# Another order of the routing work in the last attention step of an attention and expert kernel

**Profile.** The page is one execution under the profiler, slowest core; times in us unless marked ns, Lnnn a source line. Parts: engine busy times, 40 slices in busy tenths (PEclk is TensorE's granted clock), DMA queues, the critical chain, the costliest instruction groups (busy, mean ns, idle before and its releaser), DMA issues. The chain is left out here.

```text
span 519.9 us, 11732 instructions
## 1 busy us (share of the span) xinstructions
PE 450.3 (87%) x4092; PEld 384.9 (74%) x4092; DVE 380.8 (73%) x942; ACT 280.7 (54%) x574; POOL 245.5 (47%) x276
## 2 busy tenths in 40 slices
PE   4978778887999999999768988689997998999993
PEld 3645755765878687877657977579997998888883
DVE  5779786897878888869575567867663577756886
ACT  4658175374484848665483447536564655644330
POOL 4929164536134243402155737205773276607771
PEclk9988897898899999999985999989998999999996
DMA  8375433136564562735222216416996688855543
GB/s 268 99 254 141 117 90 107 27 105 189 176 189 149 177 197 63 222 118 148 52 62 91 94 45 208 153 40 216 287 282 216 176 271 257 264 175 178 183 148 112
DMA packets 60206, 82.48 MB, mean 159 GB/s; under 512 B 10188, under 2 KB 41141, under 8 KB 60149
## 3 DMA queue, kind: packets, MB, share of 16 engines
q1 hardware_dynamic: 54005, 64.94, 40.6%
q0 software_dynamic: 6144, 16.79, 10.0%
HBM read 32.75 MB, written 35.97 MB: 132 GB/s over the span
## 5 line engine op out<-in xcount | busy, mean ns | idle before, releaser
L772 POOL TENSOR_TENSOR p_lo<-pf,p_hi 128x512 bf16<-128x512 f32 (+1 forms) x24 | 28.8, 1200 | 88.2 <-ACT pf L1081 88.2
L2207 PE MATMUL ps_g<-wt,xt_hi 128*128 x312 | 66.2, 295 | 2.1 <-issue 1.2
L1075 ACT ACTIVATE p_hi<-ps_sc 128x512 f16<-128x512 f32 (+1 forms) x80 | 48.8, 610 | 35.5 <-PE ps_sc L1457 28.4
L1208 DVE TENSOR_REDUCE mx<-ps_mx 128x6 f32<-128x462 f32 (+1 forms) x96 | 53.4, 578 | 12.1 <-PE ps_mx L1426 12.1
L772 DVE TENSOR_TENSOR p_lo<-pf,p_hi 128x512 bf16<-128x512 f32 (+1 forms) x56 | 47.2, 842 | 17.2 <-ACT pf L1081 16.9
L2207 PEld LDWEIGHTS ps_g<-wt,xt_hi 128*128 128x128 f32 x312 | 51.6, 192 | 2.6 <-issue 2.6
L1081 ACT ACTIVATE pf<-ps_sc 128x512 f32<-128x512 f32 (+1 forms) x80 | 49.1, 614 | 2.7 <-POOL p_lo L772 2.7
L1426 PE MATMUL ps_mx<-kmax,q_hi 128*128 128x308 f32 (+2 forms) x128 | 49.1, 442 | 0.0
L2207 PE MATMUL ps_g<-wt,xt_lo 128*128 x156 | 44.3, 284 | 0.0
L1791 POOL DMA_INDIRECT raw<-outs_by_slot,region x32 | 30.6, 955 | 28.9 <-DMA outs_by_slot<-yp 16.1
L2007 DVE TENSOR_TENSOR xt_lo<-ps_r,xt_hi 128x512 fp32r<-128x512 f32 (+1 forms) x40 | 27.0, 678 | 22.5 <-ACT xt_hi L1802 22.1
(11 more groups left out here) (237 smaller groups left out, 1465.8 us busy)
## 6 DMA issues: line engine op xcount, KB each, us to landing
rows_by_slot<-raw SPq DMA_DIRECT2D x8, 1280.0 KB, 5.8
region<-rows_by_slot SPq DMA_DIRECT2D x38, 256.0 KB, 3.4
outs_by_slot<-yp SPq DMA_DIRECT2D x38, 256.0 KB, 3.2
qpair<-q_hi SPq DMA_DIRECT2D x128, 64.0 KB, 2.0
x_res<-x_d SPq DMA_DIRECT2D x8, 512.0 KB, 5.8
qpair<-q_lo SPq DMA_DIRECT2D x64, 64.0 KB, 2.0
out_d<-x_res SPq DMA_DIRECT2D x7, 512.0 KB, 3.6
k_blocks<-region SPq DMA_DIRECT2D x3, 616.0 KB, 3.1
```

The lines of the kernel that those rows point to most:

```text
L772: engine.tensor_tensor(p_lo[0:rows, j], pf[0:rows, j % NPF], p_hi[0:rows, j], ALU.subtract).then_inc(done, 1)
L1075: nc.scalar.activation(p_hi[0:rows, j], ps_sc[j % 2][0:rows], ACT.Exp)
L1208: v_.tensor_reduce(mx[:, i, h0:h1], ps_mx[n % 2][:, 0:(h1 - h0) * KEYS].rearrange("p (h k) -> p h k", k=KEYS), AX.X, ALU.max).then_inc(mx_ ...
L2207: last = mm_(ps_g[b][:, t * 2 * DE:(t + 1) * 2 * DE], x[:, b, t, k], wt[:, bass.ds(e, 1), w + k].rearrange("p o d -> p (o d)"), start=(j = ...
```

**Starting point.**

- time, median of 3 runs: 519.91 us (517.5 to 523.18)
- the profiled execution's own time: 521.68 us
- its span: 519.9 us
- granted TensorE clock, mean: 0.943
- TensorE matmul busy: 450.3 us (87%)
- VectorE busy: 380.8 us (73%)
- ScalarE busy: 280.7 us (54%)
- GpSimd busy: 245.5 us (47%)

**Reference program.**

```python
x = x + xattn(layernorm(x), ctx, ctx, mask, wq, bq, wk, bk, wv, bv, wo, bo)   # 16 heads, 77 keys, softmax
x = x + ffn(layernorm(x), ...)

def ffn(x):                                                     # x: (4, 1024, 256)
    shared_out = (silu(x @ shared_gate) * (x @ shared_up)) @ shared_down
    router_probs = softmax(x @ router)                          # 8 experts
    topk_probs, topk_idx = top_k(router_probs, 2)
    coef = sum(one_hot(topk_idx, 8) * topk_probs[..., None], axis=2)
    expert_out = (silu(x @ gate_e) * (x @ up_e)) @ down_e       # for each expert e
    return sum_e coef[:, e] * expert_out[e] + shared_out
```

**Modification.** In step 7 alone:
- the rows of group 5 are normalised at score tile 2 instead of 4, the logits of group 4 are multiplied and taken at tile 5 instead of 6, and the logits of group 5 are taken on VectorE behind the tile loop;
- the last lowest-index search of the second expert stands at tile 6 instead of tile 1, the rank product at tile 8 instead of 3, its reading and counting at tile 8 instead of 4, the starts at tile 9 instead of 5;
- location and positions of chunk 0 move from tiles 6 and 7 to behind the second and the third `heads`, and the sums of group 6 behind the first;
- the split of the shared network's weights moves out of the tile loop: the high parts behind it on ScalarE, the low parts from GpSimd to VectorE, one before and one behind the four `heads`;
- GpSimd takes the low parts of tiles 0, 3 and 6 instead of 0, 2 and 4.

The changed last hunk keeps the place of `maxima_transposed` in steps 0 to 5 and moves it from behind the fourth to behind the second tile's value products in step 6, ahead of the last step.

```diff
--- before.py
+++ after.py
@@ -744,19 +744,18 @@
         MEASURED_AT = {(2, 4): 0, (3, 4): 1, (4, 4): 2, (5, 4): 3, (6, 4): 4, (6, 7): 5, (7, 8): 6}
         SUMMED_AT = {(2, 7): 0, (3, 7): 1, (4, 7): 2, (5, 7): 3, (6, 5): 4, (6, 8): 5, (7, 9): 6}
         NORM_AT = {2: (0,), 3: (1,), 4: (2,), 5: (3,), 6: (4, 5)}
-        ROWS_AT = {(3, 0): 0, (4, 0): 1, (5, 0): 2, (6, 0): 3, (7, 0): 4, (7, 4): 5}
+        ROWS_AT = {(3, 0): 0, (4, 0): 1, (5, 0): 2, (6, 0): 3, (7, 0): 4, (7, 2): 5}
         TURN_AT = {(3, 4): 0, (4, 4): 1, (5, 4): 2, (6, 4): 3, (7, 3): 4, (7, 7): 5}
         COPY_AT = {(3, 5): 0, (4, 5): 1, (5, 5): 2, (6, 5): 3, (7, 4): 4, (7, 8): 5}
-        LOGITS_AT = {(3, 7): 0, (4, 7): 1, (5, 7): 2, (6, 7): 3, (7, 6): 4, (7, 9): 5}
-        TAKEN_AT = {(3, 8): 0, (4, 8): 1, (5, 8): 2, (6, 8): 3, (7, 6): 4, (7, 9): 5}
-        FIRST_AT, SECOND_AT, PLACED_AT, RANKS_AT = (7, 0), (7, 1), (7, 3), (7, 4)
-        STARTED_AT, LOCATED_AT, POSITIONS_AT = (7, 5), (7, 6), (7, 7)
-        SPLIT_AT = {(7, 2): 0, (7, 3): 1}
+        LOGITS_AT = {(3, 7): 0, (4, 7): 1, (5, 7): 2, (6, 7): 3, (7, 5): 4, (7, 9): 5}
+        TAKEN_AT = {(3, 8): 0, (4, 8): 1, (5, 8): 2, (6, 8): 3, (7, 5): 4}
+        FIRST_AT, SECOND_AT, CHOSEN_AT, PLACED_AT, RANKS_AT, STARTED_AT = (7, 0), (7, 1), (7, 6), (7, 8), (7, 8), (7, 9)
+        NSPLIT = 2
 
 
         def by_pool(g):
 
-            return (0, 2, 4) if g == NG - 1 else (1, 4, 7)
+            return (0, 3, 6) if g == NG - 1 else (1, 4, 7)
 
         def low_part(g, j):
 
@@ -1000,8 +999,6 @@
                     keep_last_values()
                 for g in NORM_AT.get(step, ()):
                     routing.norm(pool, g)
-            for n in SPLIT_AT.values():
-                weights_low(pool, both, n, both.w_low_ready)
 
 
         def scalar(act):
@@ -1144,14 +1141,14 @@
                     if (g, j) in COPY_AT:
                         for k in range(2):
                             routing.rows_copied(act, COPY_AT[g, j], k, ps_t[k])
-                    if (g, j) in SPLIT_AT:
-                        act.wait_ge(mt_filled, NG)
-                        act.wait_ge(xb_ready, NT)
-                        weights_high(nc, act, both, SPLIT_AT[g, j])
                 if g == 3:
                     act.wait_ge(routing.tri_in, 16)
                     copy(routing.tri, routing.tri_f).then_inc(routing.tri_ready, 1)
                 if g == NG - 1:
+                    act.wait_ge(mt_filled, NG)
+                    act.wait_ge(xb_ready, NT)
+                    for n in range(NSPLIT):
+                        weights_high(nc, act, both, n)
                     routing.exps(act, 0)
                 if rows_next or g == NG - 1:
                     rows_high(min(g + 2, NG))
@@ -1317,28 +1314,36 @@
                         routing.logits_taken(dve, TAKEN_AT[g, j], ps_t[0])
                     if (g, j) == SECOND_AT:
                         routing.second(dve, 0)
+                    if (g, j) == CHOSEN_AT:
                         routing.chosen_both(dve, 0)
                     if (g, j) == RANKS_AT:
                         routing.ranked(dve, 0, ps_mx[0])
                         routing.counted(dve, 0)
                     if (g, j) == STARTED_AT:
                         routing.started(dve, 0)
-                    if (g, j) == LOCATED_AT:
-                        routing.located(dve, 0)
-                    if (g, j) == POSITIONS_AT:
-                        routing.positions(dve, 0)
                     if (g, j) in MEASURED_AT:
                         x = MEASURED_AT[g, j]
                         dve.wait_ge(x1_ready, TG * (x + 1))
                         routing.measured(dve, x)
-                    if (g, j) in SUMMED_AT:
+                    if (g, j) in SUMMED_AT and g < NG - 1:
                         routing.summed(dve, SUMMED_AT[g, j])
                 if scores_next:
                     maxima_parts(g + 1, 1 - u)
+                if g == NG - 1:
+                    routing.logits_taken(dve, 5, ps_t[0])
+                    weights_low(dve, both, 0, both.w_low_ready)
                 for t in range(TG):
                     heads(g, u, t)
                     if (rows_next or g == NG - 1) and t < 2:
                         rows_low(min(g + 2, NG), t)
+                    if g == NG - 1 and t == 0:
+                        routing.summed(dve, 6)
+                    if g == NG - 1 and t == 1:
+                        routing.located(dve, 0)
+                    if g == NG - 1 and t == 2:
+                        routing.positions(dve, 0)
+                if g == NG - 1:
+                    weights_low(dve, both, 1, both.w_low_ready)
                 if project_next:
                     mask_keys(dve, g + 2, mask_ready)
 
@@ -1594,7 +1599,7 @@
                     pe.wait_ge(x1_ready, TG * g)
                 for t in range(TG):
                     values(g, t)
-                    if t == TG - 1 and scores_next:
+                    if t == (TG - 1 if rows_next else 1) and scores_next:
                         if rows_next:
 
                             pe.wait_ge(xt_lo_ready, 2 * g + 6)
```

**After the run.** The edit cost 0.91% of the run time.

| | before | after |
|---|---|---|
| median of 20 runs | 518.25 us (514.3 to 525.66) | 524.81 us (518.4 to 527.18) |
| ratio, with 95% interval | | 1.0091 (1.0058 to 1.0124) |
| the profiled execution's own time | 521.68 us | 523.07 us |
| its span | 519.9 us | 521.3 us |
| granted TensorE clock, mean | 0.943 | 0.946 |

The ratio leaves out disturbed executions, the medians do not; by the ratio the change costs 0.91% of 518.25 us, 4.7 us. No engine's busy time rose by more than 0.5 us (VectorE 380.8 to 381.0, ScalarE 280.7 to 281.2). What moved is order.

A forecast was written before the change was run, and what follows sets the result against it. ScalarE's exponentials pace the score loop; behind it, norms queued after late scatter sends hold ScalarE's rows and then TensorE. Against the time before, -7.5 us for the loop and +8.6 for the late norms gave 521 us, range 515 to 526.

The forecast's parts named there:

- The score loop starts the value products 7.5 us earlier, 6.3 from the loop and 1.2 ahead of it: Last attention step: value products start at about 277.5 instead of 285.07, through a shorter loop and earlier transposed maxima.
- The waits of 2.56, 2.30 and 1.20 us that were named: TensorE's waits before the rank product, before group 5's transposes and ahead of the first score tile were all to go.
- The positions come 9.5 us after the first value product, the first send at about 287: Positions, computed behind the third head division, are known at about 287; GpSimd's first send follows, 10 us later than 277.35.
- The rows of group 6 take back nearly the whole gain: Group 6's norm, behind six sends, is ready at about 296.4; ScalarE ran its rows at 297.10 before, holding the gain.
- The train of sends: On GpSimd, 12 more sends between the norms of groups 6 and 7: some 15 us, then 2 us for the norm.
- The rows of group 7 come 2.6 us late: Group 7's norm is ready at about 313.3 against 310.70 before, making group 6's logits and TensorE 2.6 us later.
- 1.5 us of that is absorbed: Of TensorE's 2.6 us delay at the logits of group 6, small waits were to absorb 1.5 us.
- The other side: 513 us, if the rows do not hold ScalarE: If positions end by 281 or TensorE has enough other work, the loop's gain stays whole: 513 us.
- The chances: Whole kernel: 0.2 for faster by over 1%, 0.63 for within 1%, 0.17 for slower by over 1%.

**Why the prediction held, and where its terms were off.**

The prediction was 521 us, 515 to 526, against 519.91 before: no gain, because a faster attention step would be held up behind it. The kernel after took 524.81 us against 518.25 in the same comparison, 0.91% more by the ratio. The path was right and the time lies in the range, but the forecast change was 1.1 us and the measured one 4.7.

Times called "counted" are taken from the start of GpSimd's norm of group 5, the last common instruction ahead of the change (246.65 before, 244.52 after). "Rows" are ScalarE's normalised rows of a group, which need GpSimd's norm of that group.

**The main cause:** the change computes the scatter positions between VectorE's divisions by the sums instead of in the score loop, so GpSimd's first scatter send comes 11.7 us later, counted; the norms of groups 6 and 7 are queued behind six and 18 of these sends, and they hold ScalarE and then TensorE. With the norm of group 6 moved ahead of all sends, that of group 7 from behind 18 sends to behind 12, and everything else of the change kept, the kernel took 0.9927 (0.9886 to 0.9969) of the time before instead of 1.0091. With only the positions late in the kernel before, it took 1.0128 (1.0010 to 1.0245).

Point by point:

- *The score loop starts the value products 7.5 us earlier, 6.3 from the loop and 1.2 ahead of it.* Mis-sized: 5.3 us (38.42 to 33.11 us counted), of which the loop gave 3.9 (30.69 to 26.76 us) and the stretch ahead of its first score tile 1.4; in traces of two other kernels with the same loop program the loop took 1.4 us longer than that. The waits of 2.56, 2.30 and 1.20 us that were named did vanish. New ones of 2.01 and 2.98 us stand in their place: the low parts of the attention output now wait behind the search for the first expert on VectorE, and the logits of group 5 are ready at 272.88 (270.93 + 1.95) but copied at 275.63, because statistics, a low part and the starts stand ahead of the copy on VectorE. The first of the two eats up what the earlier transpose of the maxima gave: TensorE's first output projection of the step starts at 11.23 counted, against 10.93 before. Of the 7.4 us that the raw times show (285.07 to 277.63), 2.1 are drift between two executions, which was there ahead of the change.
- *The positions come 9.5 us after the first value product, the first send at about 287.* The distance is right: 9.28 us. That the send stands at 286.91 is luck: counted, the forecast was 40.35 (287 less 246.65) and the send came at 42.39, 2.0 us later, and a drift of 2.1 us hid it.
- *The rows of group 6 take back nearly the whole gain.* Right in its place and a little low: counted, they start 1.0 us later than before, so the whole gain was gone there and 1.0 us more.
- *The rows of group 7 come 2.6 us late.* The train of sends was right: 16.91 us from the rows of group 6 to those of group 7, against 16.9 forecast. They come 4.3 us late, counted, and the 1.7 us more are the mis-sized loop again, with the late send that follows from it. The half-rate clock behind the wait of 6.40 us is not what set these rows. It slowed the twelve products of two output projections to 2.70 us instead of 1.49 (299.72 to 302.42 against 300.85 to 302.34) and made VectorE's statistics, which the norm of group 7 needs, come 3.1 us later (their last instruction started at 309.31, 64.79 counted, against 308.31, 61.66 counted), but the sends kept the norm back to 311.52, 2.0 us longer still. With the norm two sends earlier the statistics were the limit, and the rows came only 0.7 us sooner.
- *1.5 us of that is absorbed.* This is the step that failed, and the prediction gave no row for it. Nothing was absorbed, and 0.9 us was added: at the end of TensorE's next long stall it is 5.2 us late (96.59 against 91.41). The clock was left out of the sum: soon behind these rows it was 0.66 for 5 us, where it was 1.00 before, and the stretch from the rows to the end of the stall took 28.2 us instead of 27.4. The other traces go with this: 27.4 us where the clock stayed at 1.00, 28.2 to 28.3 at 0.66, 29.5 and 30.1 at 0.50.
- *The other side: 513 us, if the rows do not hold ScalarE.* The condition was the right one, the size was not. With the two norms earlier, the median was 516.36 us against 519.46 before, 3.8 us by the ratio instead of 6.9, in line with the smaller gain of the loop.
- *The chances.* 0.63 stood on within 1%, which is where it came out, narrowly: the interval reaches 1.0124, and the same kernel measured again gave 1.0117 (1.0078 to 1.0157). Slower by over 1% was given 0.17, less than the 0.2 for faster by over 1%; with the loop at its true size and nothing absorbed, slower would have been the likelier of the two.

The size of the sum can be followed in the counted times: -5.3 at the value products, +1.0 at the rows of group 6, +4.3 at those of group 7, +5.2 at the end of the stall, +3.5 at the end of the span, and 4.7 us by the ratio of the times. From the end of the stall to the end of the span it is 180.2 us after and 181.8 before, and 178.3 to 182.1 in the experiments, with no order that goes with the change; single traces say no more than this of the later stage. What the moved transpose of the maxima is worth was not tried alone; the traces show its 1.4 us at the first score tile and nothing of them at the first output projection.

**What to carry to other kernels.**

A piece of work that is moved off the critical path to where its engine idles must be followed to what its result releases, and then to what stands *behind* that in the releaser's program: here the scatter had slack (with its first send as late as in the changed kernel and the norms moved, the kernel was 0.7% faster than before), but two small norms of 1.3 us each stood behind its first six and 18 sends. Place short work that other engines wait for ahead of a long train of issues, or where its own inputs come; if it stands at a fixed count of issues, its place has to be chosen anew whenever the train moves. And price a wait of TensorE with the clock behind it: one idle piece of 6 to 9 us was followed by 8 to 9 us at about half rate in these traces, and with only the norm of group 6 moved ahead of the sends, so that the same wait came later in one piece before the rows of group 7 were used, nothing was won (1.0128).

**What the runs showed of the hardware.**

- A send of an indirect scatter occupied GpSimd for about 0.96 us and came every 1.27 us, also while all its inputs were ready. Eighteen of them with one norm between put the second norm 24.6 us behind the first send (286.91 to 311.52). The Trainium skill, "DMA: Bandwidth & Descriptors", § SWDGE vs HWDGE vs iDMA, says that for DMAs issued from GpSimd a core of that engine computes the descriptors in software. The trace agrees in that the engine is busy during each send; what it does then, the trace does not show.
- The lower clock level came within a long idle stretch and lasted on behind it: 0.88 over an idle 6.4 us and then 0.50 over 8.5 us, 0.68 over an idle 8.6 us and then 0.54 over 8.9 us. It also came behind short waits, and not each time. Ahead of group 6's logits TensorE waited 1.04 to 1.45 us in four traces, and 2.5 to 7.5 us behind their start the clock was 0.66; in two others it waited 1.06 and 1.41 us there, and the clock was 1.00. So the length of one wait does not tell by itself what the clock does behind it.
- Executions of identical instructions differed by up to 6.4 us (242.28 to 248.69) at half of the span, more than the effect that was to be explained. Times counted from a common instruction just ahead of the change could be compared from one trace each, and even these differed by up to 1.4 us between executions of the same program.
